# One residual sum kept in PSUM for both projections, transposed input, and routing by Tanh in a conv, attention and mixture-of-experts kernel

## The edit

- The first residual sum stays in its bank (`SUM_BANK`). The copy t1 and its biased form t1b are gone: the first layernorm reads PSUM, the bias enters by one float32r matmul of two rows, and the second projection adds onto the bank. Other tiles change banks for it.
- x enters the sum by four float32 matmuls that transpose it (`x_sb` against the identity), in place of two float32r matmuls on a transposed input split in two parts. The second copy of x in DRAM, its load, and its split by ScalarE and VectorE are gone.
- The order of the second attention's calls changes on TensorE, ScalarE and VectorE. The second half's bias, projection and statistics come after the first expert step is issued.
- The weights of the two chosen experts come from a Tanh on ScalarE in place of a power on GpSimd and four small steps on VectorE. The logits are worked out a step or so later and the transpose of the weights is issued ahead of `second(6)` in place of behind `second(7)`.
- Half of v's image is copied by VectorE, after its second tap. Three warm-up matmuls are issued in place of five. One GpSimd addition changes places with a weight's low part.

```diff
-WARM = 5
+WARM = 3
...
-        T1_BANK, T2_BANK = (A[0] + 1, A[1] + 1), (D[0] + 1, A[1] + 1)
+        SUM_BANK = (A[0] + 1, A[1] + 1)
...
-            sp.dma_start(xT_sb[:, :, :], x_tok).then_inc(s_l0w, 16)
...
-            def biased(hf):
-                pool.wait_ge(s_t1, hf + 1)
-                bias = ab_sb[:, :].unsqueeze(1).to_broadcast([P, TH, C])
-                nc.gpsimd.tensor_tensor(halves(t1b, hf), halves(t1, hf), bias, ALU.add).then_inc(s_t1b, 1)
...
+            nc.gpsimd.tensor_tensor(bias_r[:, :, :], ab_sb[:, :].unsqueeze(1).to_broadcast([2, TH, C]),
+                                    bias_lo[:, :].unsqueeze(1).to_broadcast([2, TH, C]), ALU.add).then_inc(s_brow, 1)
...
-            pool.wait_ge(s_second, 1)
-            nc.gpsimd.tensor_tensor(pexp[:, :], con[:, C_EULER:C_EULER + 1].to_broadcast([P, NT]), lsecond[:, :],
-                                    ALU.pow).then_inc(s_pexp, 1)
...
             add_up(0, 0)
+            low(3, 0)
             add_up(1, 0)
-            low(3, 0)
             add_up(0, 1)
...
-            image(1)
+            act.wait_ge(s_qkv, 3)
+            nc.scalar.copy(img[:, 1, 0:B // NH, PAD:PAD + H, PAD:PAD + W],
+                           ps[:, 4, :].rearrange("p (b h w) -> p b h w", b=B // NH, h=H)).then_inc(s_img, 1)
...
-            nc.scalar.copy(xhi[:, :], xT_sb[:, :, :].rearrange("p t c -> p (t c)")).then_inc(s_xthi, 1)
...
-            residual(T1_BANK, t1, 0, 0, s_t1)
             attention_turned(3)
             normed(0)
             exp_k(0)
-            residual(T1_BANK, t1, 1, 0, s_t1)
+            exp_q(0)
             value(0)
-            exp_q(0)
             normed(1)
             exp_k(1)
-            value(1)
             exp_q(1)
             attended(0)
+            value(1)
             nc.scalar.activation(warm[:, :], yc[:, 0, 0:1], ACT.Silu)
-            residual(T2_BANK, t2, 0, 1, s_t2)
+            second_residual(0)
             first_sum(0)
+            ffn_input(0)
             attended(1)
-            ffn_input(0)
-            residual(T2_BANK, t2, 1, 1, s_t2)
...
+                if k == 6:
+                    act.wait_ge(s_margin, 1)
+                    nc.scalar.activation(tanhs[:, :, :], margin[:, :, :], ACT.Tanh).then_inc(s_tanh, 1)
...
+            def norm1(hf):
+                dve.wait_ge(s_rstd, hf + 1)
                 for t in range(hf * TH, (hf + 1) * TH):
-                    nc.vector.tensor_scalar(tn[:, t, :], src[:, t, :], mv[:, t, 0:1], rstd[:, t:t + 1],
+                    nc.vector.tensor_scalar(tn[:, t, :], ps[:, SUM_BANK[hf], (t % TH) * C:(t % TH + 1) * C],
+                                            mv[:, t, 0:1], rstd[:, t:t + 1], ALU.subtract, ALU.mult).then_inc(s_tn, 1)
...
+                if n == IMAGE_AT:
+                    dve.wait_ge(s_qkv, 3)
+                    nc.vector.tensor_copy(img[:, 1, B // NH:B, PAD:PAD + H, PAD:PAD + W],
+                                          ps[:, 5, :].rearrange("p (b h w) -> p b h w", b=B // NH, h=H))\
+                        .then_inc(s_img_d, 1)
...
-            nc.vector.tensor_tensor(xlo[:, :], xT_sb[:, :, :].rearrange("p t c -> p (t c)"), f32(xhi[:, :]),
-                                    ALU.subtract).then_inc(s_xtlo, 1)
...
             statistics1(0)
             divide(3)
-            norm(t1, 0, 0, s_t1)
+            norm1(0)
             statistics1(1)
             feature_k(0)
-            norm(t1, 1, 0, s_t1)
             feature_q(0)
+            norm1(1)
             mask_kv(0)
             divide1(0)
             feature_k(1)
             feature_q(1)
+            statistics2(0)
             mask_kv(1)
-            statistics2(0)
+            norm2(0)
             divide1(1)
-            norm(t2, 0, 1, s_t2)
             x_low(0)
-            statistics2(1)
...
-            def seconds():
+            def margins():
                 link(nc.vector.scalar_tensor_tensor(psel[:, :, :], rank[:, :, :], 1.5, lsub[:, :, :],
                                                     ALU.is_lt, ALU.mult))
-                nc.vector.tensor_reduce(lsecond[:, :], psel[:, :, :], AX_X, ALU.add).then_inc(s_second, 1)
+                link(nc.vector.tensor_reduce(lsecond[:, :], psel[:, :, :], AX_X, ALU.add))
+                nc.vector.scalar_tensor_tensor(margin[:, :, :], lsecond[:, :].unsqueeze(2).to_broadcast([P, NT, E]),
+                                               -0.5, lsub[:, :, :], ALU.mult, ALU.add).then_inc(s_margin, 1)
+                link(nc.vector.tensor_scalar(chosen[:, :, :], rank[:, :, :], 1.5, 0.5, ALU.is_lt, ALU.mult))
             def combine():
-                dve.wait_ge(s_pexp, 1)
-                link(nc.vector.tensor_scalar(ptot[:, :], pexp[:, :], 1.0, None, ALU.add))
-                link(nc.vector.reciprocal(prec[:, :], ptot[:, :]))
-                link(nc.vector.scalar_tensor_tensor(psel[:, :, :], rank[:, :, :], 1.5,
-                                                    pexp[:, :].unsqueeze(2).to_broadcast([P, NT, E]),
-                                                    ALU.is_lt, ALU.mult))
-                link(nc.vector.scalar_tensor_tensor(psel[:, :, :], rank[:, :, :], 0.5, psel[:, :, :],
-                                                    ALU.is_lt, ALU.max))
-                nc.vector.tensor_tensor(comb[:, :, :].rearrange("p e t -> p t e"), psel[:, :, :],
-                                        prec[:, :].unsqueeze(2).to_broadcast([P, NT, E]), ALU.mult).then_inc(s_comb, 1)
+                dve.wait_ge(s_tanh, 1)
+                nc.vector.scalar_tensor_tensor(comb[:, :, :].rearrange("p e t -> p t e"), tanhs[:, :, :], 1.0,
+                                               chosen[:, :, :], ALU.add, ALU.mult).then_inc(s_comb, 1)
...
             hidden(0)
-            norm(t2, 1, 1, s_t2)
+            statistics2(1)
+            low_hidden(0)
             hidden(1)
-            low_hidden(0)
+            norm2(1)
+            hidden(2)
+            low_hidden(1)
             x_low(1)
-            for k in range(1, ALL):
+            for k in range(2, ALL):
+                if k == 7:
+                    combine()
                 if k + 1 < ALL:
                     hidden(k + 1)
                 low_hidden(k)
-                if k == 3:
+                if k == 4:
                     logits()
-                if k == 4:
+                if k == 5:
                     ranks()
-                if k == 5:
-                    seconds()
                 if k == 6:
-                    combine()
+                    margins()
...
-                mm(ps[:, T1_BANK[hf], :], ident_r[:, :], xhi[:, cols(hf)], True, False)
-                mm(ps[:, T1_BANK[hf], :], ident_r[:, :], xlo[:, cols(hf)], False, False)
+                for t in range(hf * TH, (hf + 1) * TH):
+                    mm(ps[:, SUM_BANK[hf], (t % TH) * C:(t % TH + 1) * C], x_sb[:, t * P:(t + 1) * P], ident,
+                       t % TH == 0, False)
...
-                part1(hf, A[hf] + 1, 2, s_v1m)
+                part1(hf, D[hf] + 1, 2, s_v1m)
...
+                mm(ps[:, SUM_BANK[hf], :], ones_r[:, :], bias_r[:, :, :].rearrange("p t c -> p (t c)"), False, False,
+                   True)
...
             key1(0)
+            query1(0)
             value1(0)
-            query1(0)
             start_sum(0)
             key_values(0)
             normed(1)
             attend(0)
             key1(1)
-            value1(1)
             query1(1)
             attend_turn(0)
+            value1(1)
+            project1(0)
             key_values(1)
-            project1(0)
+            residual(0)
             attend(1)
-            residual(0)
+            normed2(0)
             attend_turn(1)
...
             first(0)
+            start_sum(1)
+            project1(1)
             pe.wait_ge(s_acc0, 1)
             first(1)
+            first(2)
             residual(1)
-            first(2)
+            first(LAG)
             normed2(1)
-            first(LAG)
             second(0)
-            pe.wait_ge(s_glo, 1)
-            pe.wait_ge(s_xlo, NH)
-            pe.wait_ge(s_acc0, NH)
-            for hf in range(NH):
-                split_mm(ps[0:E, GATE[hf], :], ghi[:, :], glo[:, :], xhi[:, cols(hf)], xlo[:, cols(hf)], True, True)\
-                    .then_inc(s_gT, 1)
             for k in range(1, ALL):
                 if k + LAG < ALL:
                     first(k + LAG)
-                if k == 3:
+                if k == 6:
+                    pe.wait_ge(s_comb, 1)
+                    nc.tensor.transpose(ps[0:NT * E, GATE[1], 0:P], comb[:, :, :].rearrange("p e t -> p (e t)"),
+                                        ident).then_inc(s_tpc, 1)
+                second(k)
+                if k == 1:
+                    pe.wait_ge(s_glo, 1)
+                    pe.wait_ge(s_xlo, NH)
+                    pe.wait_ge(s_acc0, NH)
+                    for hf in range(NH):
```

(116 more changed lines are left out.)

42 lines of the change are left out of this document (13 added, 29 removed).

## The program it belongs to

```python
x = x + conv(attention0(qkv(x), depthwise5x5(qkv(x))), w_proj)   # layer 0
t = tokens(x)                                                    # (1024, 128)
n = layernorm(t)
q, k, v = act(n @ Wq.T), act(n @ Wk.T), n @ Wv.T                 # act(z) = z + 1 if z > 0 else exp(z)
t = t + heads(q @ (k.T @ v) / (q @ k.sum())) @ W_out.T + b_out   # layer 1, linear attention, 8 heads
n = layernorm(t)
logits = n @ gate_w.T                                            # 8 experts
w, i = top_k(logits, 2); w = softmax(w)
t = t + sum(w_e * (silu(n @ w1[e].T) * (n @ w3[e].T)) @ w2[e].T for e in range(8))
```

## Baseline

| | |
|---|---|
| time, median of 3 runs | 199.97 us (199.28 to 200.37) |
| the profiled execution's own time | 199.71 us |
| its span in the trace | 197.9 us |
| TensorE busy | 180.8 us (91%) |
| VectorE busy | 154.0 us (78%) |
| ScalarE busy | 91.7 us (46%) |
| GpSimd busy | 60.4 us (31%) |
| TensorE busy in 0 to 12 us | 9.67 of 12.00 us |
| TensorE busy in 56.2 to 82.0 us | 22.29 of 25.80 us |
| TensorE busy in 97.3 to 127.8 us | 25.10 of 30.50 us |
| TensorE busy in 127.8 to 197.9 us | 65.53 of 70.10 us |

### Its profile

The page is one execution under the profiler, slowest core; times in us unless marked ns, Lnnn a source line. Parts: engine busy times, 40 slices in busy tenths (PEclk is TensorE's granted clock), DMA queues, the critical chain, the costliest instruction groups (busy, mean ns, idle before and its releaser), DMA issues.

```text
span 197.9 us, 3681 instructions
## 1 busy us (share of the span) xinstructions
PE 180.8 (91%) x1545; PEld 136.2 (69%) x1545; DVE 154.0 (78%) x245; ACT 91.7 (46%) x163; POOL 60.4 (31%) x47
## 2 busy tenths in 40 slices
PE   7979999998998898899886699899999999999990
PEld 6435566657987677676664488688888788888860
DVE  0899999998656959485497569786788787887984
ACT  3270280006232536466332485456656656565450
POOL 8000000009304402100124037930575245642322
PEclk9999999999999999999999999999999999999998
DMA  5799200000000000000000050410020020200202
GB/s 192 227 420 417 126 3 3 3 3 3 0 0 5 0 0 0 0 5 0 0 0 0 17 205 0 147 67 0 0 109 0 0 106 0 106 3 0 108 0 106
DMA packets 3840, 11.79 MB, mean 60 GB/s; under 512 B 944, under 2 KB 1904, under 8 KB 3568
## 3 DMA queue, kind: packets, MB, share of 16 engines
q1 hardware_dynamic: 3536, 11.10, 15.0%
q10 hardware_dynamic: 288, 0.46, 0.6%
HBM read 11.00 MB, written 0.56 MB: 58 GB/s over the span
## 4 chain that ended last, share of the span: by engine, by line
PE 74%; DVE 14%; POOL 5%; ACT 3%; issue 2%; DVEq 0%; POOLq 0%
PE ps L758 70%; DVE q L709 3%; POOL acc L310 2%; PE ps L769 2%; DVE hlo L714 1%; DVE tn L560 1%; POOL wlo L290 1%; ACT att0T L473 1%; DVE yc L722 1%; PE ps L835 1%; DVE comb L704 1%; PE ps L789 1%; DVE bn L548 1%; POOL pexp L331 1%; DVE acc L753 1%
## 5 line engine op out<-in xcount | busy, mean ns | idle before, releaser
L709 DVE TENSOR_TENSOR q<-ps,att0T 128x512 f32<-128x512 f32 x48 | 33.1, 689 | 19.0 <-ACT att0T L473 19.0
L473 ACT ACTIVATE att0T<-ps 128x512 f32<-128x512 f32 x48 | 28.7, 598 | 36.1 <-PE ps L758 36.1
L758 PE MATMUL ps<-xhi,whi 128*128 128x512 f32 x96 | 38.5, 401 | 6.1 <-DVE q L709 5.6
L290 POOL TENSOR_TENSOR wlo<-exp_sb,whi 128x768 fp32r<-128x768 f32 (+1 forms) x16 | 27.5, 1725 | 51.7 <-DVE dacc L627 39.7
L714 DVE TENSOR_TENSOR hlo<-q,hhi 128x512 fp32r<-128x512 f32 x48 | 42.2, 880 | 0.1
L758 PE MATMUL ps<-xlo,whi 128*128 128x512 f32 x96 | 38.0, 396 | 0.0
L758 PE MATMUL ps<-xhi,wlo 128*128 128x512 f32 x96 | 38.0, 395 | 0.0
L627 DVE SCALAR_TENSOR_TENSOR dacc<-qpad,dwq_sb,dacc 128x1120 f32<-128x1120 f32 x24 | 33.2, 1385 | 0.8
L310 POOL TENSOR_TENSOR acc<-acc,yc 128x512 f32<-128x512 f32 x15 | 19.8, 1321 | 38.0 <-DVE yc L722 38.0
L479 ACT CAST hhi<-q 128x512 fp32r<-128x512 f32 x48 | 29.4, 613 | 3.2 <-DVE q L709 3.2
L758 PE MATMUL ps<-img,cw 32*32 32x512 f32 x800 | 28.2, 608 | 1.5 <-ACT img L357 1.2
(11 more groups left out here) (136 smaller groups left out, 200.5 us busy)
## 6 DMA issues: line engine op xcount, KB each, us to landing
exp_sb<-experts_d SPq DMA_DIRECT2D x2, 2304.0 KB, 13.6
att<-comb_d SPq DMA_DIRECT2D x8, 512.0 KB, 3.5
xT_sb<-x_tok_d SPq DMA_DIRECT2D x1, 512.0 KB, 5.6
out_d<-acc SPq DMA_DIRECT2D x2, 256.0 KB, 2.1
x_sb<-x_d SPq DMA_DIRECT2D x1, 256.0 KB, 3.3
x_sb<-x_d ACTq DMA_DIRECT2D x1, 256.0 KB, 3.7
con<-consts_d SPq DMA_DIRECT2D x1, 236.5 KB, 3.6
wqkv_sb<-w_qkv_d ACTq DMA_DIRECT2D x1, 192.0 KB, 3.5
```

Source lines behind the costliest of these rows:

```text
L290: nc.gpsimd.tensor_tensor(wlo[:, e % 2, at], exp_sb[:, e, at], f32(whi[:, e % 2, at]), ALU.subtract).then_inc(s_wlo, 1)
L473: nc.scalar.activation(sil[:, k % 2, :], ps[:, FIRST[0] + k % 2, :], ACT.Silu).then_inc(s_sil, 1)
L709: nc.vector.tensor_tensor(hid[:, k % RING, :], ps[:, FIRST[1] + k % 2, :], sil[:, k % 2, :], ALU.mult)\
L758: return nc.tensor.matmul(dst, lhsT, rhs, start=start, stop=stop)
```

## Expected

TensorE bounds most of the kernel, but the chain through VectorE where the change acts. Attention -1.4, transposes of x +0.4, routing -2.5, start +0.1 sum to -3.4 us: 196.5 us, 8 times in 10 between 193.6 and 199.3 us.

## On the chip

Faster: a run takes 3.8% less time than it did.

| | before | after |
|---|---|---|
| time, median of 4 runs | 199.89 us | 192.26 us (192.05 to 192.56) |
| ratio of the times, 95% interval | | 0.9621 (0.9591 to 0.9651) |
| span of the profiled execution | 197.9 us | 190.6 us |
| TensorE busy | 180.8 us | 178.7 us |
| VectorE busy | 154.0 us | 150.7 us |

The change makes the kernel 7.6 us faster, about twice the 3.4 us that was forecast. Three marks that both traces have divide the spans: the end of q's mixing matmuls after the convolution, the start of the first expert step, and the start of TensorE's last unbroken run of 267 matmul records.

A forecast was written before the change was run, and what follows sets the result against it.

The forecast's parts named there:

- The step that failed: Routing: power, four small steps and weights step leave VectorE's chain; 2.5 of 5.4 us of TensorE's waits go.
- The work moved behind the first expert step: Second attention: the second half's projection, 1.06 us, and bias, 0.4 us, now come behind the first expert step.
- The second attention: Attention up to the first expert step: it starts some 2.8 us earlier; net 1.4 us saved after the moved work.
- 0.4 us given back for the transposes of x: Attention sum: the float32 transposes of x cost back about 0.4 us.
- the norms of the first half: Attention: norms without GpSimd beside them, 1.11 for 1.94 us; with the earlier start about 0.8 us on each of two steps.
- the 0.6 us that was counted: Attention: the bias's identity matmul of 1.02 us becomes one pass of about 0.4 us, saving 0.6 us.
- The start: Start: two fewer warm-ups give 0.5 us or nothing, image copy lengthens VectorE's taps 0.65 us; 0 to 0.2 us lost.
- The way to slower: Tanh's table not Silu's: two 1.28 us loads plus about 1 us slow first projections, 200.5 us; chance of slower 0.09.

## Review

### Why the forecast of 196.5 us was wrong

**The main cause.** Of the 7.6 us, 5.75 us come from the routing, that is the Tanh in place of the power and the small steps, and the routing calls at their new places. Put alone on the kernel before it took 194.01 us against 199.76 us. The gain comes from waits between engines that each take their calls in the written order. Before, VectorE stood 2.85 us at the logits and ScalarE 5.14 us at the transposed weights, both with an expert step's work already possible behind that call, and `hidden` stood behind the weights chain. TensorE, which runs only three steps ahead, waited 5.4 us in all. In the kernel after it waits 0.2 us. The Trainium skill, "PSUM — Partial Sum Buffer", section "Engine vs sequencer instructions", states that the queues of ScalarE, VectorE and GpSimd are strict first in, first out; the rows with 2.85 and 5.14 us agree.

**The step that failed.** The forecast said that of the 5.4 us of TensorE's waits 2.5 us would go, and not all, since the transpose of the weights now stands earlier and waits for the Tanh. Measured in the kernel with the routing alone, the stretch of expert steps became 5.6 us shorter (45.86 to 40.25 us), so the term that was put at 2.5 us was 5.6 us. Four of the five waits went, 4.6 us. Each stop cost 0.26 us on top of its wait: around the wait of 1.72 us three matmuls start at 105.90, 108.00 and 108.34 us, 2.44 us where unbroken ones need twice 0.23 us. The fifth wait, of 0.82 us and behind the routing, stayed until the rest of the change came. The transpose did not wait behind a slow chain: in the kernel after it was 1.15 us from the second logit to the weights, where it had been 4.84 us, and the weights ended at 102.61 us, just before TensorE came to them at 102.77 us. The forecast took the shorter chain as a saving of VectorE's time and left the moved calls without a price.

The places and the chain are each needed. With the Tanh kept and the calls put back the kernel took 197.95 us, 5.7 us over the kernel after, of which some 1.6 us is one stop (a wait of 1.32 us and the 0.26 us that a stop adds) that neither the kernel before nor the one after has. With the power and the small steps back at the new places it took 195.7 to 195.9 us in its shorter executions, 3.5 us over, and the trace of a longer one has TensorE waiting 3.35 us for the weights. The sum of the two losses, 9.2 us, is above the 5.75 us that they bring together. Moving only the transposes of the logits on the kernel before took 1.7 us off, with the long chain still there.

**The work moved behind the first expert step cost less than counted.** The forecast charged 1.46 us for the second half's projection and bias, and TensorE spends 1.35 us on them. From the kernel with the routing alone to the kernel after, the stretch of expert steps grew by 0.36 us only (40.25 to 40.61 us), as the time in it without a matmul fell from 1.04 to 0.20 us. The moved work seems to take the place of waits; it was not moved alone.

**The second attention came out near the forecast as a sum.** The first expert step was to start 2.8 us earlier, with 0.4 us given back for the transposes of x. Counted from the end of q's mixing it starts 2.73 us earlier, 1.35 us of it by the moved work. The single terms were not tried apart, and those that the forecast names add up to 3.2 us and not 2.8 us. Two of them can be read: the norms of the first half read PSUM in 1.36 us where they took 1.94 us beside GpSimd, 0.58 us and not 0.8 us, and the bias takes 0.49 us where it took 1.02 us, about the 0.6 us that was counted.

**The start shows no loss that is clear of noise.** 0 to 0.2 us were to be lost. Between the two traces it is 0.83 us, but in a trace of the kernel before with only the transposes of the logits moved, much later on, q's mixing ended at 49.57 us, 0.87 us after the 48.70 us of the kernel before. The difference lies in the convolution's length. It started 0.48 us earlier in the kernel after (11.60 against 12.08 us) but took 33.07 us where it had taken 32.19 us, with a wait of 0.8 us that no engine of the profile accounts for (0.3 us before); with only the logits' transposes moved it took 32.70 us, with such a wait of 0.7 us. What makes that wait stays open. The kernel after has a part of its own as well: VectorE's taps ended 1.2 us later, by the image copy of 0.68 us and by one tap of 2.28 us beside GpSimd's bias steps. With those steps moved away that tap is 1.39 us at most. The kernel then took 191.97 us, and with the image copied by ScalarE 191.75 us, neither clear of 192.26 us.

**The way to slower did not come.** The forecast feared a table for the Tanh that is not Silu's, two loads of 1.28 us, and slow first projections of about 1 us, and gave 200.5 us for it; on top of 196.5 us these make 200.1 us. The trace after has two table loads in all, both there before, and the Tanh takes 0.26 us.

### What to carry to other kernels

Where several engines work through one pipeline in written order, look for rows in which an engine that is not the bottleneck stands still at a side task while its next main task is ready: such a row can be worth what the bottleneck waits for soon after, and moving that one call behind a main task can free it (the transposes of the logits, moved alone, took 1.7 us off). Price the place of a call apart from its duration, and price both together, as a call put ahead of the bottleneck's work pays only if the chain that feeds it is short. Where the bottleneck already waits, work that is moved there may fill the wait: here 1.35 us of it lengthened the stretch by 0.36 us. And before a difference of under 1 us in one stretch is explained, look at how far two traces with the same code in that stretch differ, 0.87 us here.

### What the runs showed of the hardware that was not expected

**The clock fell to half after a wait was over, in one trace.** The kernel with the power and the small steps put back at the new places took 195.69, 195.88, 199.67 and 199.68 us. In its profiled execution, that of 199.67 us, TensorE waited from 105.13 to 108.48 us for the weights. These are stretches of that profile (us, busy and count, granted clock, DMA share, GB/s):

```profile
107.00:108.50 1.50, 0.02 (x1) 1.00 0.00 0
108.50:110.00 1.50, 1.50 (x6) 0.75 0.00 0
110.00:111.00 1.00, 1.00 (x4) 0.50 0.01 4
111.00:112.00 1.00, 1.00 (x4) 0.50 0.12 29
112.00:112.90 0.90, 0.90 (x4) 0.62 0.06 23
112.90:114.00 1.10, 1.10 (x7) 1.00 0.69 287
```

The granted clock was 0.50 (1.2 GHz) for some 3 us after work had resumed, and matmuls of 512 columns started 0.43 us apart in place of 0.23 us, about 1.5 us lost. In the kernels before and after, whose longest waits of TensorE in this part are 1.7 and 0.2 us, the granted clock reads 1.00 from 80 to 128 us. The shorter two executions have a mean granted clock of 0.998 over the whole span and this one 0.991, so with the same instructions the drop did not come each time; what decides it is not shown. In this same execution q's mixing ended 2.1 us later than in the kernel after, by the slow first projections below. The two together are 3.6 of the 3.9 us that it is over the shorter ones, of which no trace was kept.

**With fewer warm-ups the first projections were longer and uneven.** The first projections (12 records of 512 columns) of the kernel before, with five warm-ups, and then of the kernel after, of the one with the power put back and of the one with GpSimd's bias steps moved behind VectorE's taps, all with three:

```profile
5.54 5.31 PE L758 MATMUL ps<-x_sb,wqkv_sb 128*128 128x512 f32 x12
```

```profile
4.69 5.42 PE L774 MATMUL ps<-x_sb,wqkv_sb 128*128 128x512 f32 x12 [0.58 <-DMA wqkv_sb<-w_qkv_d]
```

```profile
4.69 8.18 PE L779 MATMUL ps<-x_sb,wqkv_sb 128*128 128x512 f32 x12 [0.58 <-DMA wqkv_sb<-w_qkv_d]
```

```profile
4.27 6.88 PE L773 MATMUL ps<-x_sb,wqkv_sb 128*128 128x512 f32 x12 [0.16 <-DMA wqkv_sb<-w_qkv_d]
```

They start 0.9 to 1.3 us earlier, but last from 5.4 to 8.2 us. They end at 10.85 us before, and at 10.11, 12.87 and 11.15 us in the others. The two other traces with five warm-ups have 5.3 and 5.6 us, the two others with three have 5.9 and 6.2 us. In the longest, the records from 5.71 to 9.98 us start 0.85 us apart where 0.43 us is usual, though the granted clock reads 1.00 there. That the warm-ups make this was not tried: the change also leaves out a load of 512 KB at the start, and five warm-ups on the kernel after were not run. The profile of the kernel after has the shortest projections of the five with three warm-ups, so its stretch up to q's mixing may be on the lucky side.

**A short step can take a long one's time.** The same step of VectorE is short or long by what GpSimd does. The first small step on 8 columns took 1.76 us in the kernel with the power put back, where it started 0.07 us after a GpSimd step of 1.80 us, and 0.18 us in the kernel before, where none ran. The weights step was the other way round: 1.91 us in the kernel before, beside this step of GpSimd, and 0.27 us with the power put back, where none ran.

```profile
105.45 1.81 POOL L290 TENSOR_TENSOR wlo<-exp_sb,whi 128x768 fp32r<-128x768 f32 x1 [0.97 <-ACT whi L361]
```

The long steps end 0.03 and 0.13 us after GpSimd's. The Trainium skill, "SBUF — State Buffer", section "SBUF: two separate sides", states that VectorE, when it works in a two-port mode or reads two inputs from SBUF (this only against a GpSimd instruction that reads SBUF), needs a pair of ports that it shares with GpSimd, and that whichever starts first has the pair for its whole instruction. The weights step, which reads two inputs from SBUF, agrees.
